# Two-layer graph network on eight cores: each adjacency tile read as two rows of 4 KB per partition instead of one of 8 KB

## The chip, the cores and the metric

The kernel runs on the eight cores of one Trainium2 chip (cores 0 to 3 on one die, 4 to 7 on the other). Every core runs the same program on its own data; nothing is exchanged between them. The metric is the device time of the slowest core in microseconds, as the median of several runs. What the host does before the launch (sorting the inputs into the order in which the cores read them) is not in the time.

## The reference

There are 8192 nodes with 128 features and an adjacency matrix of 8192 x 8192 int32. Two residual layers are computed:

```python
def _L0(x, adj, W, b):                 # 8192 x 128
    a = (adj == 1).astype(x.dtype)
    deg = jnp.sum(a, axis=1, keepdims=True)
    return (jnp.einsum('ij,jf->if', a, x) / deg) @ W.T + b

def _L1(h, adj, W, a):                 # graph attention
    wh = h @ W
    e = wh @ a[:128] + (wh @ a[128:]).T
    e = jnp.where(e > 0, e, 0.2 * e)
    e = jnp.where(adj > 0, e, -9e15)
    return jax.nn.elu(jax.nn.softmax(e, axis=-1) @ wh)

x = x + _L0(relu(layernorm(x)), adj, L0_W, L0_b)
x = x + _L1(relu(layernorm(x)), adj, L1_W, L1_a)
```

The second layer needs the first layer's result for all nodes, so every core reads the whole adjacency matrix (256 MB) for the first layer and keeps only its own 1024 rows' bits for the second.

## The kernel before

The host cuts the adjacency matrix into 256 tiles of 512 x 512 int32, 1 MB each, in the order in which the core needs them; in memory a tile is 128 rows of 8 KB, one after another, one row for each partition. The core's sixteen blocks of target nodes take 16 tiles each. A tile passes through four stages:

- **SP** issues the tile's load (L327) into one of the six buffers of `adj_in`. Ahead of load g it waits until VectorE has read tile g-6 (L323), and, for the core's own 32 tiles (steps 32 to 63), until ScalarE has read it too (L325). The loads of x go out between the first tiles (L321), in the same queue. The last tile alone is loaded as two halves (L331), each 4 KB from each partition's row of 8 KB.
- **VectorE** compares the tile with 1 and writes 0 or 1 in fp16 into one of the four `eq` buffers (L632). It waits for the whole tile: one semaphore for each buffer of the ring, raised to 16 times the number of its loads.
- **ScalarE** turns the core's own tiles into gates (L399, `gt`), which VectorE packs into bits (L640).
- **TensorE** multiplies the 16 pieces of 128 x 128 of a tile with the features and a column of ones (L866), which adds up sums and degrees in PSUM over a block's 16 steps.

Between these steps each engine does, in an order written out by hand, what belongs to the block before (layer norm, logits, exponentials) and, from step 64 on, the units of the attention (unpack a mask L724, weights L736 on VectorE, eight products L897 on TensorE). The order is the same on each run: every engine has its own list, and semaphores tie the lists together. After the last tile some chain of VectorE, TensorE and ScalarE work is left, which ends in three stores.

Where the change is: the load at L327, the last tile's two loads at L331, and the host's arrangement of `in_adj`.

Of the kernel before, what the change touches and what calls it, by code (L numbers as in the profile page):

```python
# [25 lines left out]
P = 128  # L26
CORES = 8
BLOCKS = 16
# [19 lines left out]
def two_layer_gnn(nc, x, adj, par, out):  # L48
    D = par.shape[2]
    TJ = x.shape[0] // (BLOCKS * P * D)  # L50
    STEPS = adj.shape[0]
    TILE = adj.shape[2]
    HALVED = [STEPS - 2, STEPS - 1]
    HALF_TILE = TILE // 2
    BLK = TJ * P
# [12 lines left out]
    ADJ_RING, EQ_RING, GT_RING, PROB_RING, Y_RING = 6, 4, 2, 2, 4  # L68
# [5 lines left out]
    LAST = BLOCKS - 1  # L74
    assert TILE == TJ * BLK and STEPS == BLOCKS * CHUNKS and D == P and OWN == 2

# [6 lines left out]
    N = len(parts)  # L83
    HALF = WHOLE
    step0 = [sum(n for _, _, n in parts[:p]) for p in range(N + 1)]

    def tiles_of(p):
# [34 lines left out]
    with ctx:  # L122
        def sb(name, shape, dt):
            return ctx.enter_context(nc.sbuf_tensor(name, shape, dt))
# [4 lines left out]
        def sem(name):  # L129
            return ctx.enter_context(nc.semaphore(name))  # L130

        xs = sb("xs", [P, JT, D], F32)
        h = sb("h", [P, JT, HW], F16)
        adj_in = sb("adj_in", [P, ADJ_RING, TILE], I32)
        eq = sb("eq", [P, EQ_RING, TILE], F16)
        gt = sb("gt", [P, GT_RING, TJ, BLK], U8)
# [67 lines left out]
        def strip_tiles(b):  # L204
            return b * PER_BANK, min((b + 1) * PER_BANK, OWN_TILES)
# [22 lines left out]
        adj_loaded = [sem(f"adj_loaded{r}") for r in range(ADJ_RING)]  # L228
# [66 lines left out]
        def own_steps_upto(g):  # L295
            return len([s for s in OWN_STEPS if s <= g])

        def eq_wait(engine, g, half=0):

            engine.wait_ge(eq_made, g + len([h for h in HALVED if h < g]) + half + 1)  # L300
# [4 lines left out]
        @block.sync  # L305
        def _(sp):
            def load_x(q):

                n = X_PARTS[q]
                first = sum(X_PARTS[:q])  # L310
                size = n * TJ * D
                sp.dma_start(xs[:, first * TJ:(first + n) * TJ, :].rearrange("p t d -> p (t d)"),
                             x[first * TJ * D * P:(first * TJ * D + size) * P].rearrange("(p f) -> p f", p=P)
                             ).then_inc(x_loaded[q], 16)

            load_x(0)
            sp.dma_start(par_s[:].rearrange("p k f -> p (k f)"), par.rearrange("p k f -> p (k f)")).then_inc(par_loaded, 16)
            load_x(1)
            for g in range(STEPS):
                for q in X_BEFORE.get(g, []):  # L320
                    load_x(q)  # L321
                if g >= ADJ_RING:
                    eq_wait(sp, g - ADJ_RING)  # L323
                    if own_steps_upto(g - ADJ_RING):
                        sp.wait_ge(gt_made, own_steps_upto(g - ADJ_RING))  # L325
                if g < STEPS - 1:
                    sp.dma_start(adj_in[:, g % ADJ_RING], adj[g]).then_inc(adj_loaded[g % ADJ_RING], 16)  # L327
                else:
                    for half, loaded in enumerate([adj_loaded[g % ADJ_RING], last_loaded]):
                        part = slice(half * HALF_TILE, (half + 1) * HALF_TILE)  # L330
                        sp.dma_start(adj_in[:, g % ADJ_RING, part], adj[g][:, part]).then_inc(loaded, 16)  # L331
            for b in range(STRIP_BANKS):
                lo, hi = strip_tiles(b)
                sp.wait_ge(out_made, b + 1)
                sp.dma_start(out[:, lo:hi, :], rest_own[:, lo:hi, :]).then_inc(out_stored, 16)
            sp.wait_ge(out_stored, 16 * STRIP_BANKS)
# [25 lines left out]
        def _(act):  # L362
# [39 lines left out]
            def take_sums(p):  # L402
                if p >= 1:
                    act.wait_ge(x1_made, 2 * p)
                for k in range(parts[p][1]):
                    if k < parts[p][1] - 1:
                        act.wait_ge(agg_done, sum(n - 1 for _, n, _ in parts[:p]) + k + 1)
                    else:
                        act.wait_ge(eq_used, step0[p + 1])
                    nc.scalar.activation(agg_raw[:, k, :], agg_ps[:, bank_of(p, k), 0:HW],  # L410
                                         ACT.Copy).then_inc(agg_taken, 1)
# [136 lines left out]
        def _(dve):  # L548
# [73 lines left out]
            def equal(g, halves=(0, 1)):  # L622
# [4 lines left out]
                for half in halves:  # L627
                    part = slice(half * HALF_TILE, (half + 1) * HALF_TILE) if g in HALVED else slice(0, TILE)
                    if g == STEPS - 1 and half == 1:
# [204 lines left out]
        def _(pe):  # L834
# [17 lines left out]
            def aggregate(p, s):  # L852
# [5 lines left out]
                width = tiles * P  # L858
                columns = TILE // width
                for i in range(tiles):  # L860
# [159 lines left out]
```

## Time and profile before

| | |
|---|---|
| Time, median of 3 runs | 837.48 us (836.88 to 839.98) |
| Profiled execution, its own time | 841.08 us |
| Its span on the slowest core (core 1) | 839.3 us (cores: 833.7 to 839.3) |
| TensorE matmul busy | 653.0 us (78%) |
| VectorE busy | 552.4 us (66%) |
| ScalarE busy | 267.3 us (32%) |
| DMA traffic | 274.35 MB, mean 327 GB/s |

The span runs from the first to the last instruction of the slowest core; the profiled execution's own time has 1.8 us around it and is 3.6 us over the median of the three runs. Engine shares are averages over the whole span. The DMA line of the page tells how busy the core's sixteen DMA engines are in each fortieth of the span, the line under it how many GB/s they moved. A packet is one contiguous piece that one DMA engine moves; each DMA also ends with one very short packet on each engine, which raises the semaphore.

### The profile page before, as it was taken

What the parts mean: (1) busy time and instruction counts of PE and PEld (TensorE: products, weight loads), DVE (VectorE), ACT (ScalarE), POOL (GpSimd) and SP (SyncE); (2) the same over time, 40 slices, a digit from 0 to 9 for tenths busy, and PEclk for the clock granted to TensorE, in tenths of its full rate; (3) what the DMA queues carried; (4) which work ended last, traced back from release to release, by engine and by line L of the source; (5) the groups of instructions that cost most, each with busy time, mean ns of one, the idle gap of its engine ahead of it and who ended that gap; (6) DMA issues with size and microseconds to landing.
All of it is one profiled execution on the core that took longest, in us unless ns stands there. A gap on an engine that the chain in (4) does not pass through costs nothing.

```text
span 839.3 us, 13493 instructions; the slowest of 8 cores (833.7 to 839.3 us)
## 1 busy us (share of the span) xinstructions
PE 653.0 (78%) x5358; PEld 544.6 (65%) x5358; DVE 552.4 (66%) x1137; ACT 267.3 (32%) x465; POOL 25.4 (3%) x28
## 2 busy tenths in 40 slices
PE   3997656756769887887978888877886868877886
PEld 2886544644658776775867767665665657756775
DVE  6775546776676767666675666756556567667767
ACT  4682218879730301203030120301212031223454
POOL 0001000000000000000000000000000000100000
PEclk9999999998999999999999989999999999999999
DMA  8999999998999999999999999999999999999991
GB/s 269 337 339 332 338 337 343 333 339 298 314 345 342 344 324 335 343 337 340 333 341 339 341 331 341 341 337 331 344 343 337 335 339 340 330 343 337 344 317 44
DMA packets 38366, 274.35 MB, mean 327 GB/s; under 512 B 4256, under 2 KB 4640, under 8 KB 5280
## 3 DMA queue, kind: packets, MB, share of 16 engines
q1 hardware_dynamic: 38304, 273.50, 96.7%
q8 instruction: 42, 0.69, 0.3%
q14 instruction: 20, 0.16, 0.1%
HBM read 272.96 MB, written 0.52 MB: 326 GB/s over the span
## 4 chain that ended last, share of the span: by engine, by line
DMA 77%; DVE 10%; ACT 5%; PE 4%; issue 2%; SPq 1%; DVEq 0%; ACTq 0%
DMA adj_in<-in_adj 77%; DVE eq L632 7%; PE agg_ps L866 3%; ACT gt L399 2%; DVE xs L663 2%; ACT L399 1%; DVE stats L669 1%; ACT L441 0%; PE side_ps L848 0%; ACT y L431 0%; PE strip_ps L840 0%; SPq L327 0%; PE strip_ps L897 0%; ACT y L452 0%; PE strip_ps L848 0%
## 5 line engine op out<-in xcount | busy, mean ns | idle before, releaser
L866 PE MATMUL agg_ps<-h,eq 128*128 128x257 f16 x4096 | 517.1, 282 | 161.9 <-DVE eq L632 156.9
L866 PEld LDWEIGHTS agg_ps<-h,eq 128*128 128x128 f16 x4096 | 400.1, 101 | 265.9 <-DVE eq L632 193.3
L632 DVE TENSOR_SCALAR eq<-adj_in 128x2048 f16<-128x2048 int32 (+1 forms) x258 | 315.0, 1221 | 236.1 <-DMA adj_in<-in_adj 230.8
L410 ACT ACTIVATE agg_raw<-agg_ps 128x257 f32<-128x257 f32 x63 | 23.4, 385 | 349.7 <-PE agg_ps L866 348.3
L897 PE MATMUL strip_ps<-y,prob 128*128 128x129 f32 x1024 | 124.9, 275 | 2.5 <-DVE prob L736 1.4
L897 PEld LDWEIGHTS strip_ps<-y,prob 128*128 128x128 f32 x1024 | 119.4, 192 | 4.0 <-issue 1.7
L736 DVE SCALAR_TENSOR_TENSOR prob<-r_row,g_col,mask 128x1024 f32<-128x1024 f32 (+1 forms) x66 | 82.5, 1252 | 2.9 <-issue 0.7
L399 ACT ACTIVATE gt<-adj_in,cst 128x2048 uint8<-128x2048 int32 x32 | 62.5, 1994 | 37.0 <-DMA adj_in<-in_adj 37.0
L422 ACT ACTIVATE rstd<-mean_var,cst 128x4 f32<-128x4 f32 (+2 forms) x22 | 6.5, 296 | 113.7 <-DVE mean_var L672 113.7
L355 POOL TENSOR_TENSOR xs<-xs,par_s 128x512 f32<-128x512 f32 x16 | 20.2, 1263 | 690.8 <-DVE xs L663 630.1
L663 DVE SCALAR_TENSOR_TENSOR xs<-agg_raw,scale_deg,xs 128x128 f32<-128x128 f32 x126 | 36.8, 348 | 1.5
L431 ACT ACTIVATE y<-xs,shift,rstd 128x128 f32<-128x128 f32 x63 | 26.5, 485 | 24.5 <-DVE shift L573 24.5
L441 ACT ACT_TABLE_LOAD x22 | 28.2, 1283 | 1.4 <-DVE v_col L712 1.0
L422 ACT ACT_TABLE_LOAD x21 | 26.9, 1283 | 0.4
L377 ACT ACTIVATE normed<-xs,shift,rstd 128x128 f32<-128x128 f32 x64 | 26.2, 483 | 0.4 <-DVE shift L573 0.4
L640 DVE SCALAR_TENSOR_TENSOR gt<-gt 128x256 int32<-128x256 int32 x32 | 13.5, 422 | 12.2 <-ACT gt L399 12.1
L452 ACT ACTIVATE y<-y 128x128 f32<-128x128 f32 x60 | 19.5, 391 | 0.6
L724 DVE TENSOR_SCALAR mask<-bits 128x256 int32<-128x256 int32 x64 | 18.3, 287 | 1.7 <-ACT r_row L467 1.7
L712 DVE CUSTOM_DVE_ANT_0 junk<-y,wa_row 128x128 f32<-128x128 f32 x64 | 15.3, 288 | 6.1 <-ACT y L431 6.0
L840 PE MATMUL strip_ps<-ident,normed 128*128 128x128 f32 x64 | 11.4, 307 | 7.3 <-ACT normed L377 7.3
L563 DVE BATCH_NORM_STATS2 stats<-xs 128x6 f32<-128x128 f32 x64 | 13.1, 277 | 5.8 <-DMA xs<-in_x 5.7
L669 DVE BATCH_NORM_STATS2 stats<-xs 128x6 f32<-128x128 f32 x64 | 14.6, 283 | 0.8
(90 smaller groups left out, 188.1 us busy)
## 6 DMA issues: line engine op xcount, KB each, us to landing
adj_in<-in_adj SPq DMA_DIRECT2D x255, 1024.0 KB, 17.4
xs<-in_x SPq DMA_DIRECT2D x3, 1024.0 KB, 18.5
xs<-in_x SPq DMA_DIRECT2D x2, 512.0 KB, 6.2
adj_in<-in_adj SPq DMA_DIRECT2D x2, 512.0 KB, 14.1
out_rows<-adj_in SPq DMA_DIRECT2D x2, 192.0 KB, 1.9
par_s<-in_par SPq DMA_DIRECT2D x1, 320.0 KB, 6.1
out_rows<-adj_in SPq DMA_DIRECT2D x1, 128.0 KB, 1.8
```

Source lines behind the costliest of these rows:

```text
L377: last = nc.scalar.activation(normed[:, c % 2, k, :], xs[:, j, :], ACT.Identity, bias=shift[:, j:j + 1], scale=rstd[:, j:j + 1])
L399: nc.scalar.activation(gt[:, n % GT_RING].rearrange("p k f -> p (k f)"), adj_in[:, g % ADJ_RING], ACT.Sigmoid, bias=gate_bias, scale=GATE) ...
L410: nc.scalar.activation(agg_raw[:, k, :], agg_ps[:, bank_of(p, k), 0:HW], ACT.Copy).then_inc(agg_taken, 1)
L422: nc.scalar.activation(rstd[:, js[0]:js[-1] + 1], mean_var[:, js[0]:js[-1] + 1, 1], ACT.Sqrt, bias=eps).then_inc(std1_made, 1)
L431: last = nc.scalar.activation(y[:, y_of(j), 0:D], xs[:, j, :], ACT.Relu, bias=shift[:, j:j + 1], scale=rstd[:, j:j + 1])
L441: nc.scalar.activation(g_col[:, js[0]:js[-1] + 1], v_col[:, 0:len(js)], ACT.Exp, bias=g_bias, scale=1.0 - LEAK).then_inc(g_made, 1)
L632: nc.vector.tensor_scalar(eq[:, g % EQ_RING, part], adj_in[:, g % ADJ_RING, part], 1.0, None, ALU.is_equal).then_inc(eq_made, 1)
L663: last = nc.vector.scalar_tensor_tensor(out=xs[:, j, :], in0=sums[:, k, half * D:(half + 1) * D], scalar=scale_deg[:, k:k + 1], in1=xs[:, ...
L669: last = nc.vector.bn_stats(stats[:, j, :], xs[:, j, :])
L736: nc.vector.scalar_tensor_tensor(out=prob[:, slot, own], in0=r_row[:, own], scalar=g_col[:, n:n + 1], in1=mask[:, slot].rearrange("p b f - ...
L866: mm = nc.tensor.matmul(agg_ps[:, bank_of(p, i), 0:HW], eq[:, g % EQ_RING, k * width + i * P:k * width + (i + 1) * P], h[:, s * columns + ...
L897: mm = nc.tensor.matmul(strip_out(i), prob[:, n % PROB_RING, i * P:(i + 1) * P], y[:, y_of(n), :], start=(n == 0 and i % PER_BANK == 0), s ...
```

## The change

Each tile of 1 MB is stored by the host as two halves of 512 KB, one behind the other: first the first 4 KB of all 128 partitions, then the second 4 KB of all 128. The load of a tile is still one DMA into the same buffer, but its source is a pattern of two rows for each partition, 4 KB each, 512 KB apart; in the buffer they lie side by side as before. The last tile's two loads now read 512 KB in one piece each; before, they read 4 KB of every 8 KB. Which data are loaded, the ring, the semaphores and their counts, and the order of the instructions on every engine are the same as before; SP's load changes its form from 128 x 2048 to 128 x 2 x 1024 elements.

```diff
-    TILE = adj.shape[2]
+    TILE = 2 * adj.shape[3]
...
                 if g < STEPS - 1:
-                    sp.dma_start(adj_in[:, g % ADJ_RING], adj[g]).then_inc(adj_loaded[g % ADJ_RING], 16)
+                    sp.dma_start(adj_in[:, g % ADJ_RING].rearrange("p (h f) -> p h f", h=2),
+                                 adj[g].rearrange("h p f -> p h f")).then_inc(adj_loaded[g % ADJ_RING], 16)
                 else:
                     for half, loaded in enumerate([adj_loaded[g % ADJ_RING], last_loaded]):
                         part = slice(half * HALF_TILE, (half + 1) * HALF_TILE)
-                        sp.dma_start(adj_in[:, g % ADJ_RING, part], adj[g][:, part]).then_inc(loaded, 16)
+                        sp.dma_start(adj_in[:, g % ADJ_RING, part], adj[g][half]).then_inc(loaded, 16)
...
         in_maps.append({"in_x": np.concatenate([part.reshape(-1) for part in parts]),
-                        "in_adj": ordered.reshape(BLOCKS * BLOCKS, P, tj * blk), **shared})
+                        "in_adj": np.ascontiguousarray(
+                            ordered.reshape(BLOCKS * BLOCKS, P, 2, tj * blk // 2).transpose(0, 2, 1, 3)), **shared})
```

On SP's list, from the second load of x to the end of the program, the loads of the tiles stand where they stood:

```order
 L312 DMA xs<-in_x 128x2048
-L327 DMA adj_in<-in_adj 128x2048 x2
+L327 DMA adj_in<-in_adj 128x2x1024 x2
 L312 DMA xs<-in_x 128x2048
-L327 DMA adj_in<-in_adj 128x2048 x251
-L331 DMA adj_in<-in_adj 128x1024 x2
-L335 DMA out_rows<-adj_in 128x384 x2
-L335 DMA out_rows<-adj_in 128x256
+L327 DMA adj_in<-in_adj 128x2x1024 x251
+L332 DMA adj_in<-in_adj 128x1024 x2
+L336 DMA out_rows<-adj_in 128x384 x2
+L336 DMA out_rows<-adj_in 128x256
```

Only the form of the 255 loads has changed (the lines behind them are one further down in the file); no load has moved.

## Rows read from the trace of the kernel before

**Rows 1.** The page: chain that ended last; DMA share and rate in forty slices.
```profile
DMA  8999999998999999999999999999999999999991
GB/s 269 337 339 332 338 337 343 333 339 298 314 345 342 344 324 335 343 337 340 333 341 339 341 331 341 341 337 331 344 343 337 335 339 340 330 343 337 344 317 44
...
DMA 77%; DVE 10%; ACT 5%; PE 4%; issue 2%; SPq 1%; DVEq 0%; ACTq 0%
```

**Rows 2.** The waits in 220 to 800 us: engine, line, releaser, us in total, times, longest.
```profile
DVE eq L632 <- DMA adj_in<-in_adj: 181.4, 132, 3.2
...
SPq L327 <- DVE eq L632: 498.9, 183, 5.2
```

**Rows 3.** Busy time by stretch, core 0, then core 1; last two columns DMA share, GB/s.
```profile
core 0: us, PE busy (x) PEld busy (x) DVE busy (x) ACT busy (x) POOL busy (x), PEclk, DMA share, GB/s
...
220.00:800.00 580.00, 473.90 (x3961) 398.74 (x3959) 383.69 (x682) 114.44 (x237) 17.90 (x12) 0.98 1.00 338
...
core 1: us, PE busy (x) PEld busy (x) DVE busy (x) ACT busy (x) POOL busy (x), PEclk, DMA share, GB/s
...
40.00:60.00 20.00, 18.83 (x167) 17.15 (x166) 15.36 (x47) 15.20 (x37) 0.00 (x0) 1.00 1.01 339
...
260.00:280.00 20.00, 18.40 (x163) 16.34 (x160) 12.60 (x14) 2.83 (x5) 0.00 (x0) 1.00 0.99 344
...
300.00:320.00 20.00, 17.59 (x152) 15.00 (x149) 11.82 (x12) 0.00 (x0) 0.00 (x0) 1.00 1.01 320
...
220.00:800.00 580.00, 469.69 (x3919) 395.19 (x3920) 381.36 (x679) 112.71 (x231) 17.90 (x12) 0.98 1.00 338
```

**Rows 4.** DMA of the whole span (page): packets by size; the SP queue's packets, MB, share.
```profile
DMA packets 38366, 274.35 MB, mean 327 GB/s; under 512 B 4256, under 2 KB 4640, under 8 KB 5280
...
q1 hardware_dynamic: 38304, 273.50, 96.7%
...
adj_in<-in_adj SPq DMA_DIRECT2D x255, 1024.0 KB, 17.4
```

**Rows 5.** DMA of core 1 in 220 to 800 us, the same columns.
```profile
DMA packets 26899, 196.17 MB, mean 338 GB/s; under 512 B 2985, under 2 KB 2985, under 8 KB 2985
...
q1 hardware_dynamic: 26856, 195.56, 99.6%
```

**Rows 6.** DMA of core 1 in 818 to 820 us, then in 821 to 823 us.
```profile
DMA packets 51, 0.25 MB, mean 125 GB/s; under 512 B 6, under 2 KB 6, under 8 KB 35
...
q1 hardware_dynamic: 51, 0.25, 30.0%
...
DMA packets 28, 0.10 MB, mean 49 GB/s; under 512 B 4, under 2 KB 4, under 8 KB 28
...
q1 hardware_dynamic: 28, 0.10, 12.0%
```

**Rows 7.** Core 1's busy time in 808 to 810 us; its DMA in 812 to 814; core 4's busy time there.
```profile
808.00:810.00 2.00, 2.00 (x20) 1.96 (x20) 1.86 (x6) 0.00 (x0) 0.00 (x0) 1.00 1.01 365
...
DMA packets 105, 0.60 MB, mean 301 GB/s; under 512 B 12, under 2 KB 12, under 8 KB 51
...
q1 hardware_dynamic: 105, 0.60, 101.5%
...
812.00:814.00 2.00, 1.27 (x13) 0.99 (x11) 1.02 (x3) 0.74 (x4) 0.00 (x0) 1.00 0.97 328
```

**Rows 8.** The tile `in_adj`: SP's issue durations (ns, least/median/most) and landing times.
```profile
L327 SPq DMA_DIRECT2D adj_in<-in_adj x255: 327/328/695, 2.6 to 806.1; - x128
...
DMA to landing us min/median/max: 7.0/17.4/31.3
```

**Rows 9.** The last work in order of time on VectorE: start, duration, idle before.
```profile
816.37 1.23 DVE L632 TENSOR_SCALAR eq<-adj_in 128x2048 f16<-128x2048 int32 x1 [1.79 <-DMA adj_in<-in_adj]
...
823.28 0.69 DVE L632 TENSOR_SCALAR eq<-adj_in 128x1024 f16<-128x1024 int32 x1
...
824.55 0.68 DVE L632 TENSOR_SCALAR eq<-adj_in 128x1024 f16<-128x1024 int32 x1
```

**Rows 10.** The waits of SP's queue over the whole span.
```profile
SPq L325 <- ACT gt L399: 90.3, 32, 7.2
```

## The prediction

> **What bounds the kernel now.** I read the chain of waits first, then the DMA line of the page beside the waits, then packets. The chain that ended last is 77% DMA, and the sixteen DMA engines are 90% busy or more in nearly every fortieth of the span at 330 to 345 GB/s [rows 1]. VectorE, the first to touch a tile, waits 181.4 us for loads in 220 to 800 us, while SP waits 498.9 us there for buffers to come free [rows 2]: the queue is always full, and the DMA share is 1.00 at a rate of 338 GB/s [rows 3]. A tile takes 17.4 us from issue to landing [rows 4] and one is done every 3.10 us (1.0486 MB / 338 GB/s), so 5.6 of the six buffers are under way. TensorE has room: 470 of those 580 us. So the time is, nearly, bytes over rate, and the whole question is what the rate does when a row is 4 KB.
>
> The rate has two possible owners. One is the engine: a fixed time for each packet and a time for each byte. The other is whatever the cores read from. For this I work out what a packet takes. In 220 to 800 us there are 26,856 packets on SP's queue, 2,985 of them short, so 23,871 rows of 8 KB; 99.6% of 16 x 580 us is 9,243 us, or 387 ns a row [rows 5]. At the end, when loads run out, rows go faster. In 821 to 823 us 24 rows of 4 KB (28 packets less 4 short) take 12.0% of 32 us, 160 ns each, with the short ones at nothing; in 818 to 820 us 29 rows of 4 KB and 16 of 8 KB take 9.6 us, which leaves (9.6 - 29 x 0.160) / 16 = 310 ns for one of 8 KB [rows 6]. So an engine can move 8 KB in 310 ns, and in the middle needs 387: it stands still for 77 ns a row. Cores 0 and 1 have 338 GB/s alike, at a share of 1.00 [rows 3]; the same row of the other six cores has 338 or 339. I read this as a limit outside the engine: the engines wait for data, with 20% in hand.
>
> **The change part by part.**
>
> *Twice the packets.* 255 tiles x 128 rows are 32,640 rows of 8 KB; they become 65,280 of 4 KB, and SP's queue 38,304 + 32,640 = 70,944 packets instead of 38,304 [rows 4]. One engine moves 255 x 8 = 2,040 of the old rows. At the engine's own pace two rows of 4 KB cost 2 x 160 - 310 = 10 ns more than one of 8 KB; over 2,040 rows that is 20 us (8 ns and 16 us are as good a reading of rows rounded like these). With 77 ns of standing still behind each row to take it up, I put it at 0. If that cover is gone, 16 to 20 us.
>
> *Other places.* Two rows that an engine takes in turn now lie 512 KB apart, and a row's end is a jump twice as often. No row shows this pattern, so I bound it. Below: at 310 ns instead of 387 the stream would be 20% shorter, 161 us; I leave this end out, because the best 20 us of the stretch run at 344 GB/s [rows 3], 2% over the mean, and 2 us at best at 365 [rows 7]. Above: in 812 to 814 us rows of 4 KB run beside rows of 8 KB at full load. 105 packets, 12 short, 39 of 4 KB and 54 of 8 KB, fill 101.5% of 32 us [rows 7]; with 387 ns for the 8 KB rows the others took (32.5 - 20.9) / 39 = 297 ns, far over half of 387. Taken for all rows it would be 2 x 297 - 387 = 207 ns x 2,040 = 420 us. But those rows were every other 4 KB of the tile, which the change does away with, and core 4 at the same time moved 328 GB/s at a share of 0.97 [rows 7], so I leave that end out too. Between them the nearest row is the steady one, 338 GB/s: I take 0, and keep for the range the best and worst 20 us, 344 and 320 GB/s [rows 3].
>
> A rule speaks against the change: the Trainium skill, "DMA: Bandwidth & Descriptors", in "Latency and other measured facts", has copies at a row pitch of 512 KiB at 207 GB/s where a padded pitch gives 214. By that the stream would be 3.4% longer, an estimated 28 us. The rows of before don't settle it: in the old layout the rows of partitions p and p + 64 of one tile were 512 KB apart already and were read by the same DMA, within the 338 GB/s.
>
> *SP's issue.* A load's issue takes 328 ns, 695 at most [rows 8]. With twice the rows, say twice: 0.7 us of each 3.10 us. SP waits 498.9 us in 183 waits [rows 2], 2.7 us each, so this is hidden: 0. At the start twelve loads follow each other without a wait, six of them tiles; the last would go out some 2 us later, under a landing time that reaches 31.3 us [rows 8]: 0 again. Were SP late, the price would be these 2 us, once.
>
> *The last tile* now reads 512 KB in one piece. By the 297 ns above against 193, an engine's 16 rows could gain 1.7 us. But VectorE's last wait for a load ends at 816.37, and both last halves' compares stand behind other work of VectorE [rows 9]. So 0, at best -1.7.
>
> *What is late next.* Were the rate higher, TensorE would come up: it is busy 18.83 of 20 us at 40 to 60, 18.40 at 260 to 280 [rows 3], so a gain of up to 6% meets no wall but in the first 80 us. Were it lower, a little would be hidden: SP waits 90.3 us for ScalarE's gates [rows 10], and in two fortieths of 21 us the rate falls to 298 and 314 [rows 1]; (40 + 24) / 338 of 21 us are 4 us lost to that already, which a slower stream would not lose again.
>
> The sum: 0 + 0 + 0 + 0, on an execution of 841.08 us with a span of 839.3, so 841 us again. The median of the runs is 3.6 us lower, and a time is measured like that median: I predict 837 us.
>
> **The rivals.** *The rate rises.* Shorter rows from two places share the source more evenly, and part of the 77 ns goes. For: it is standing time, a fifth of a row, and the rate swings from 320 to 344 GB/s over 20 us on one pattern. Against: all eight cores sit on the same 338, as at a cap. Price: 273.5 MB at 338 GB/s are 809 us. At 344, the best 20 us, they are 795; at 347, a third of the way to the 365 of the best 2 us, 788. So 14 to 21 us less, 816 to 823 us. One measured case points there: the Trainium skill, "DMA: Bandwidth & Descriptors", in "iDMA fabric — 4 AXI ports for 8 engines, asymmetric across TPBs", has DMAs of 1 MiB with 4 KiB rows at about 702 GB/s for the two cores of a pair, and says that these measurements are unchecked. At 351 GB/s for a core I estimate 779 us of stream and 807 us in all; no run here has yet shown such a rate over 20 us.
>
> *The fixed part is not hidden.* An engine's standing still may come in bursts, with all others going at 310 ns; then most rows pay the 10 ns and the bursts stay. Price 16 to 20 us, so 853 to 857 us. It decides if rows of 4 KB come out near (387 + 9) / 2 = 198 ns instead of 193. For: an average of 387 says nothing of how it is spread. Against: the rate is equal on all cores, and so not set by engines.
>
> *The two places collide.* The jump costs more waiting in memory itself, as the 297 ns rows may hint. With the fixed part hidden, at the worst 20 us, 320 GB/s, the stream needs 855 us, 46 more; at 327, a third of the way back, 27 more: 864 us, to 883 at the far end.
>
> *The change doesn't do what it says.* The two rows may be put together again into one packet of 8 KB, since they lie side by side in the buffer. Then packets stay at 38,304 and the time at 837 us; this counts with my forecast.
>
> **How the numbers follow.** Within 0.5% (833 to 842 us), which is about what a measurement of this kernel can tell from no change: 0.37. That is my forecast, with its own range of 833 to 842. The rate rises: 0.34. The fixed part shows: 0.20. The two places collide: 0.09. So faster 0.34, same 0.37, slower 0.29. The range from 811 to 859 us takes in the rise to 349 GB/s (784 us of stream) and the whole of the fixed part with its 2 us of slower issue; outside are the collision at 0.09 and a still larger rise at some 0.08.
>
> **What would show it.** Right: 70,944 packets, a DMA share of 1.00 and 337 to 339 GB/s in 220 to 800 us, 193 ns for each row of 4 KB, a landing time near 17.4 us, and VectorE's waits for loads near 181 us. The rise: over 341 GB/s, a landing time under 17.1 us, shorter waits of VectorE. The fixed part: 330 to 332 GB/s at a share of 1.00 and 197 or 198 ns a row. The collision: under 328 GB/s with longer waits of VectorE, and the source, not the engine, at fault if the last rows of 4 KB still take 160 ns. The forecast is wrong if the rate in that stretch moves by more than 1%, either way, or if SP's issue grows over 3 us, which would starve the queue.

## The result and the profile after

The changed kernel takes 855.26 us (median of 4 runs, 853.88 to 855.85) where the kernel before takes 837.18 (median of 4): a ratio of 1.0198, with a 95% interval of 1.0177 to 1.0220. It is 18.1 us slower. The forecast was 837 us, no change, in a range of 811 to 859 us. The time lies in that range, but no change is not what came: the kernel is slower by far more than its runs scatter. The rival that names this time is the fixed part that is not hidden (853 to 857 us).

The page of the changed kernel, DMA by fortieth, packets and loads, against [rows 1] and [rows 4]:

```profile
span 853.9 us, 13493 instructions; the slowest of 8 cores (845.2 to 853.9 us)
...
DMA  8999999999999999999999999999999999999991
GB/s 261 340 327 337 326 335 330 305 335 306 320 339 322 341 326 334 337 326 340 322 337 332 330 332 323 339 329 331 335 325 342 323 336 327 334 328 337 331 312 56
DMA packets 71006, 274.35 MB, mean 321 GB/s; under 512 B 4256, under 2 KB 4640, under 8 KB 70560
...
q1 hardware_dynamic: 70944, 273.50, 96.5%
...
adj_in<-in_adj SPq DMA_DIRECT2D x255, 1024.0 KB, 17.7
```

The bytes are the same and the engines are as busy, but the rate is lower nearly everywhere. The packets of 8 KB have become packets of 4 KB: 70,944, the number forecast. In the stretch of 220 to 800 us the slowest core (core 0) shows, by busy time, by DMA and by waits (against [rows 3], [rows 5] and [rows 2]):

```profile
220.00:800.00 580.00, 471.09 (x3870) 393.28 (x3868) 375.79 (x666) 110.45 (x222) 17.90 (x12) 0.96 1.00 332
...
DMA packets 49814, 192.47 MB, mean 332 GB/s; under 512 B 2928, under 2 KB 2928, under 8 KB 49772
...
q1 hardware_dynamic: 49772, 191.88, 99.3%
...
DVE eq L633 <- DMA adj_in<-in_adj: 181.1, 133, 2.9
...
SPq L327 <- DVE eq L633: 488.5, 179, 5.1
```

The DMA share is still 1.00 and the rate 332 GB/s instead of 338; all eight cores have this row at 332. 46,844 packets of 4 KB (49,772 less 2,928 short) in 99.3% of 16 x 580 us are 196.7 ns each, so two rows take 393 ns where one of 8 KB took 387. The whole stream of 273.5 MB is 824 us at 332 and 809 at 338: 14.6 us, as much as the two profiled executions differ (855.71 less 841.08). The medians differ by 18.1, because the profiled execution of before was itself 3.9 us over the median; so the change's price can be read as 14.6 to 18.1 us. VectorE waits as long in the stretch as before (181.1 us, before 181.4): it handles fewer tiles in it, and its compare of a tile takes 1.23 us as before.

The averages of 387 and 197 ns hide something. The trace also has the time of each single packet. In this stretch of the kernel before (core 1), 64% of the 23,871 rows of 8 KB took 307 to 312 ns, the pace of the tail in [rows 6], and the others 526 ns on average. In the changed kernel (core 0), 82% of the 46,844 rows of 4 KB took 156 to 162 ns, and the others 361.

### The profile page after: what moved, and what is told of

It is laid out like the page before. It is cut to its first block, busy times and chain, and to the rows that moved or that the text cites. A ratio compares the mean times of both kernels' runs of the same rounds, so it can differ in the third digit from the quotient of the medians.

```text
span 853.9 us, 13493 instructions; the slowest of 8 cores (845.2 to 853.9 us)
## 1 busy us (share of the span) xinstructions
PE 661.5 (77%) x5358; PEld 547.7 (64%) x5358; DVE 553.0 (65%) x1137; ACT 267.1 (31%) x465; POOL 25.4 (3%) x28
## 3 DMA queue, kind: packets, MB, share of 16 engines
q1 hardware_dynamic: 70944, 273.50, 96.5%
## 4 chain that ended last, share of the span: by engine, by line
DMA 73%; DVE 12%; PE 6%; ACT 5%; issue 2%; SPq 1%; DVEq 0%; ACTq 0%
DMA adj_in<-in_adj 73%; DVE eq L633 7%; PE agg_ps L867 5%; ACT gt L400 2%; DVE xs L664 2%; DVE stats L670 1%; SPq L312 1%; ACT L400 1%; ACT L442 0%; ACT y L432 0%; DVE mean_var L673 0%; SPq L327 0%; PE strip_ps L898 0%; ACT y L453 0%; DVE scale_deg L660 0%
## 5 line engine op out<-in xcount | busy, mean ns | idle before, releaser
L867 PE MATMUL agg_ps<-h,eq 128*128 128x257 f16 x4096 | 524.7, 284 | 167.7 <-DVE eq L633 162.3
L670 DVE BATCH_NORM_STATS2 stats<-xs 128x6 f32<-128x128 f32 x64 | 14.6, 283 | 0.8
## 6 DMA issues: line engine op xcount, KB each, us to landing
adj_in<-in_adj SPq DMA_DIRECT2D x255, 1024.0 KB, 17.7
adj_in<-in_adj SPq DMA_DIRECT2D x2, 512.0 KB, 14.8
```

The source lines that it names most:

```text
L670: last = nc.vector.bn_stats(stats[:, j, :], xs[:, j, :])
L867: mm = nc.tensor.matmul(agg_ps[:, bank_of(p, i), 0:HW], eq[:, g % EQ_RING, k * width + i * P:k * width + (i + 1) * P], h[:, s * columns + ...
```

## The experiments

Three theories at the start. **A**: every packet costs a fixed time that nothing hides. **B**: two places 512 KB apart collide in memory. **C**: memory serves short runs worse when the next one lies far away. A's price does not depend on places; B's and C's do. The diffs show only the lines that carry an edit: the first four against the changed kernel, the others against the run that the text names.

**Two rows in one place.** The halves of a partition's row lie 256 bytes apart (a row of 8 KB with a gap in it), so packets stay at 4 KB and the engine reads on:

```diff
-adj[g].rearrange("h p f -> p h f")
+adj[g][:, :, 0:HALF_TILE]              # stored as 128 x 2 x (1024 + 64)
```

> Each partition's two rows of 4 KB lie in one place, only 256 bytes apart, so that an engine reads on through memory but still in packets of 4 KB (70,944 on SP's queue). A, the fixed time of a packet is not hidden: as the changed kernel, 332 GB/s in 220 to 800 us, 853 to 857 us. B, two places 512 KB apart collide in memory: gone here, 338 GB/s, 836 to 840 us. C, memory serves short runs worse when each jump leads far away: near 338 GB/s, 836 to 843 us.

Measured: 853.43 us, ratio 1.0195 (1.0180 to 1.0211) to the kernel before.

**Another distance.** 64 KB of padding behind each half, so 576 KB instead of 512 KB:

```diff
-adj[g].rearrange("h p f -> p h f")
+adj[g][:, 0:P].rearrange("h p f -> p h f")    # stored as 2 x (128 + 16) x 1024
```

> As the changed kernel, but the two halves of a tile are 576 KB apart instead of 512 KB (64 KB of padding behind each half), no power of two. A, fixed time of a packet: 332 GB/s, 853 to 857 us. B, collision at a power of two: 338 GB/s, 836 to 840 us. C, jumps: as the changed kernel, 853 to 857 us.

Measured: 852.52 us, ratio 1.0183 (1.0168 to 1.0198).

**No going to and fro.** Two loads of 512 KB each, one for each half:

```diff
-sp.dma_start(adj_in[...].rearrange("p (h f) -> p h f", h=2), adj[g].rearrange("h p f -> p h f"))
+for half in range(2):
+    ...
+    sp.dma_start(adj_in[:, g % ADJ_RING, part], adj[g][half])
```

> The changed kernel's memory, but each tile loaded by two DMAs of 512 KB, one for each half: an engine then reads four rows of 4 KB that follow each other (16 KB) and does not go to and fro between two places. Packets stay at 4 KB; each tile has 16 more of the short packets that raise a semaphore. A, fixed time of a packet: 853 to 857 us and up to 3 us more for the short packets. B, two places: 836 to 842 us. C, jumps: between, 838 to 848 us. If SP's issues (two a tile) starve the queue, the DMA share falls under 0.99.

Measured: 851.62 us, ratio 1.0167 (1.0146 to 1.0187). The three traces, DMA of the slowest core in 220 to 800 us (two places near each other, padded, two loads):

```profile
q1 hardware_dynamic: 49862, 192.23, 99.3%
```

```profile
q1 hardware_dynamic: 49815, 192.06, 99.3%
```

```profile
q1 hardware_dynamic: 52782, 192.19, 99.8%
```

All three move 192 MB in the stretch, as the changed kernel does, and 195.56 MB is what 8 KB rows moved [rows 5]. With the packets at 4 KB the loss stays, wherever the rows lie: B and C fall as its cause. (A small part of it may still be the places'. The padded distance loses 2.6 us less than the change, the two loads 3.5 less; the intervals of the ratios overlap, but all four times of the padded run lie below all four of the changed kernel, 851.20 to 852.62 against 853.88 to 855.85 us.)

**Rows of 2 KB.** Four rows a partition, from quarters 256 KB apart (the host's side of the edit; the load's pattern has four rows instead of two):

```diff
-ordered.reshape(BLOCKS * BLOCKS, P, 2, tj * blk // 2).transpose(0, 2, 1, 3)
+ordered.reshape(BLOCKS * BLOCKS, P, 4, tj * blk // 4).transpose(0, 2, 1, 3)
```

> Four rows of 2 KB a partition, from quarters 256 KB apart: 136,224 packets on SP's queue. A, fixed time of a packet, nothing of it hidden: three more packets for each old row instead of one, so three times the changed kernel's loss, 837 + 3 x 18 = 891 us (882 to 900), some 315 GB/s. If the standing still hides part of it, or comes up as the limit, less than linear: 860 to 875 us. B, collisions of places: not told apart here, 855 or more. C, jumps: at least three times as many, 890 or more.

Measured: 887.69 us, ratio 1.0608 (1.0591 to 1.0625): 16.9 us for each further packet of a row. Its stretch from 220 to 800 us, busy time, then DMA:

```profile
220.00:800.00 580.00, 457.31 (x3729) 381.35 (x3728) 361.28 (x632) 106.45 (x204) 17.90 (x12) 0.96 0.99 319
...
q1 hardware_dynamic: 92954, 184.62, 99.0%
```

It is nearly linear in packets: 18.1 us for one more a row, 50.6 for three more. (The count expected, 136,224, was 256 short: the last tile's rows were cut too, and the page has 136,480.)

**Rows of 16 KB.** First the base: two tiles in a load, rows of 8 KB, three buffers of two tiles. Then the two tiles' rows of a partition behind each other in memory:

```diff
+if g < STEPS - 2 and g % 2: continue
-sp.dma_start(adj_in[:, g % ADJ_RING], adj[g])
+sp.dma_start(adj_in[:, g % ADJ_RING:g % ADJ_RING + 2], adj[g:g + 2].rearrange("t p f -> p t f"))    # base
+sp.dma_start(adj_in[:, g % ADJ_RING:g % ADJ_RING + 2], adj[g // 2].rearrange("p (t f) -> p t f", t=2))   # rows of 16 KB
```

> The kernel before with two tiles in each load (2 MB, 128 x 2 rows of 8 KB that are 1 MB apart in memory), so three buffers of two tiles; only the last two tiles are loaded as before. Packets stay at 8 KB, with half as many short ones. It is the base for the next run. All theories: 338 GB/s if the queue stays full; a load is issued only when both tiles are free, so two to three loads are under way instead of five to six, and 837 to 845 us are expected, the more the coarser steps show at the start.

> The same, but the two tiles' rows of a partition lie behind each other in memory, so that a packet has 16 KB: 16,512 packets fewer than with rows of 8 KB. A, fixed time of a packet: half a packet less for each 8 KB, so half of the changed kernel's loss comes back as a gain against the paired loads with rows of 8 KB, 7 to 9 us less, some 341 GB/s. C, runs of memory: a gain too, of unknown size. If only the cut into 4 KB is dear and 8 KB is already past the knee: no difference, within 3 us.

Measured: the base 846.81 us, ratio 1.0103 (1.0070 to 1.0135); with rows of 16 KB 842.26, ratio 1.0055 (1.0036 to 1.0075). The base a little later than expected, and the gain 4.6 us where A expected 7 to 9. Slowest core, 20 to 220 and 220 to 800 us, of the base and then of the 16 KB rows:

```profile
20.00:220.00 200.00, 146.82 (x1130) 118.47 (x1130) 125.31 (x303) 122.26 (x172) 6.29 (x5) 0.91 0.99 325
220.00:800.00 580.00, 474.06 (x3921) 402.07 (x3922) 376.49 (x680) 114.75 (x227) 17.93 (x12) 0.96 1.00 338
```

```profile
20.00:220.00 200.00, 148.79 (x1132) 119.29 (x1130) 126.18 (x302) 122.10 (x173) 6.40 (x5) 0.91 0.95 323
220.00:800.00 580.00, 478.02 (x3965) 408.17 (x3965) 381.16 (x688) 117.77 (x234) 17.91 (x12) 0.96 1.00 341
```

Where the queue is full the rate rises to 341 GB/s, A's figure; ahead of 220 us the coarse loads leave the engines without work (a share of 0.95) and nothing is gained.

**Is it the engine's time at all?** A now says that an engine that stands still 77 ns a row on average pays 8 to 10 ns in full. So I gave it work that touches no shared memory: behind each tile's load a copy of 128 packets of 1 KB inside the core's own buffers. Ahead of each copy SP also waits until the copy six tiles earlier has landed.

```diff
+scratch = sb("scratch", [P, ADJ_RING, 2, D], F32)
+    sp.dma_start(scratch[:, g % ADJ_RING], par_s[:, 0:2]).then_inc(extra[g % ADJ_RING], 16)
```

> The kernel before (rows of 8 KB), and behind each tile's load a copy inside the core's own buffers: 128 packets of 1 KB and 16 short ones, 8 and 1 for each engine, which read nothing from the memory that the loads share. An engine needs about 10 + 39 ns for 1 KB by its pace on long rows, so 0.4 us for each tile beside the 2.48 us that eight rows of 8 KB need at its own pace; a tile now takes 3.10 us. A1, an engine's own time adds to its standing still: up to 255 x 0.4 = 100 us more, 920 to 940 us. A2, the engine's standing still takes up any work of its own, and the packets of 4 KB cost time in the memory they read, not in the engine: 837 to 845 us.

Measured: 863.57 us, ratio 1.0327 (1.0271 to 1.0384). Neither: 27 us are paid of 100. Slowest core, 220 to 800 us:

```profile
220.00:800.00 580.00, 456.01 (x3795) 381.83 (x3793) 368.60 (x651) 105.48 (x216) 17.90 (x12) 0.98 1.01 369
```

The sixteen engines now move 369 GB/s, 31 more than before, in the same busy time. So they did have room, as the prediction had read from 387 against 310 ns; room for bytes. The packets' own times show where it came from: the copies' packets took 46 ns each, and the time of a row of 8 KB over 309 ns fell from 77 ns on average to 45.

**As many packets, hardly any bytes.** The same copy with 64 bytes a packet, 0.11 us of an engine's time a tile:

```diff
-sp.dma_start(scratch[:, g % ADJ_RING], par_s[:, 0:2])
+sp.dma_start(scratch[:, g % ADJ_RING], par_s[:, 0, 0:16])
```

> As the run with the copies of 1 KB, but the copy behind each tile's load has 128 packets of 64 bytes: 8 for each engine and tile, as many as the change adds, and a short one, none of them reading the shared memory. By the pace of long rows (10 ns fixed) some 0.11 us of an engine's time a tile, 28 us in all; the change adds 8 x 10 ns a tile, 20 us in all, and lost 18. A1, the change's loss is the engine's own fixed time, whatever the packet does: about as large a share is paid here, 855 to 862 us. A2, an engine's own work is mostly taken up (the copies of 1 KB cost 27 of 100 us), and the packets of 4 KB are dear because each is a load from memory: 838 to 846 us.

Measured: 854.34 us, ratio 1.0218 (1.0192 to 1.0245). A quarter of the engine's time of the 1 KB copies, and 18.7 of their 26.7 us. Its DMA in 220 to 800 us, slowest core:

```profile
q1 hardware_dynamic: 52757, 193.52, 100.6%
```

This is where the number of packets came up as the quantity: 9 a tile and engine in both. The rows of 8 KB are as late as without copies here, 76 ns on average over 309.

**Spread out, and in lumps.** The two loads of 512 KB with a copy of 128 x 512 bytes behind each; and the paired loads of 8 KB rows with one of 128 x 2 KB behind each pair:

```diff
+sp.dma_start(scratch[:, g % ADJ_RING, half], par_s[:, half])     # behind each half
+sp.dma_start(scratch[:, slot], par_s[:, 0:4])                    # behind each pair
```

> The two loads of 512 KB a tile, each followed by a copy of 128 packets of 512 bytes inside the core's own buffers: by the pace of long rows 2 x (8 x 30 + 9) ns, 0.5 us of an engine's time a tile, 127 us in all, in two places instead of one. To be set against the two loads without copies, 851.6 us. A1, work that is spread out is taken up less than work in one lump: clearly over a quarter is paid, 895 us or more. A2, the engine's own work is taken up by the same share wherever it stands: 27% or 34 us, 880 to 892 us.

> The paired loads with rows of 8 KB (846.8 us), and behind each load of two tiles a copy with 128 packets of 2 KB: by the pace of long rows 8 x 88 + 9 ns, 0.71 us for two tiles, 90 us of an engine's time in all, in half as many places as with the copies of 1 KB. A1, what counts is how work is spread: less than a quarter is paid, 850 to 865 us. A2, the same share as with the copies of 1 KB: 27% or 24 us, 868 to 875 us.

Measured: 894.82 us (ratio 1.0719, 1.0678 to 1.0761) and 864.53 (1.0344, 1.0310 to 1.0380). Over its own base (14.6 us above the kernel before) the first pays 44.6 us for 18 packets a tile and engine, over its own (9.9 us) the second 19.0 for 4.5: the spread run fell on the border between its two theories, the other at the upper end of the first one's range. Place may explain both, but so do packets, without a second rule: at 8 ns the 18 are 36.7 us and the 4.5 are 9.2, and what is left, 7.9 and 9.8 us, is 10% and 12% of the time that the copies' bytes take at 310 ns for 8 KB (79 us in either run, and in the run with 1 KB, where 8.3 us are left: 11%). In the spread run SP had only 33 us of waits for buffers left in the stretch, so part of its loss may be SP's.

**The test of that.** A copy in 512 packets of 64 bytes: as much of an engine's time as the copies of 1 KB, but 33 packets instead of 9:

```diff
-sp.dma_start(scratch[:, g % ADJ_RING], par_s[:, 0:2])
+sp.dma_start(scratch[:, g % ADJ_RING, :, 0:16], par_s[:, 0, :].rearrange("p (k f) -> p k f", k=4)[:, :, 0:16])
```

> The kernel before, and behind each tile's load a copy inside the core's own buffers of 512 packets of 64 bytes: 32 for each engine and tile and one short one. At 11 ns each that is 0.36 us of an engine's time a tile, as much as with 8 copies of 1 KB (0.38 us), but 33 packets instead of 9. P, what is paid is a time for each packet, about 8 ns whatever it carries, while the bytes of a copy are nearly all taken up: 33 x 8 ns x 255 tiles = 67 us, 895 to 910 us. T, what is paid is a share of an engine's time: as with the copies of 1 KB, 27 us, 860 to 870 us.

Measured: 904.98 us, ratio 1.0804 (1.0778 to 1.0830), 67.3 us over the kernel before: P, and T is out. Its DMA and SP's waits in 220 to 800 us, slowest core:

```profile
q1 hardware_dynamic: 115361, 185.79, 103.2%
...
SPq L330 <- DVE eq L641: 149.6, 159, 3.4
```

The packets' times add up to more than the engines' whole time, so neighbouring packets overlap a little: in the trace a packet of 64 bytes takes 11 ns, of which 8 were paid. The engines do not lack work: a load lands 13.0 us after its issue, and a tile takes 3.5 us, so three to four loads are under way. SP, whose loads now take 2.4 us to issue, still waits 150 us for buffers: the loss is not SP's.

**A version for it.** Rows of 16 KB with eight tile buffers instead of six:

```diff
-ADJ_RING, EQ_RING, GT_RING, PROB_RING, Y_RING = 6, 4, 2, 2, 4
+ADJ_RING, EQ_RING, GT_RING, PROB_RING, Y_RING = 8, 4, 2, 2, 4
```

> The paired loads with rows of 16 KB (842.3 us), with eight tile buffers instead of six, so four pairs: a load of two tiles can be issued while three others are in use. P, fewer packets pay 8 ns each: against the kernel before 4.5 packets less a tile, 4.5 x 8 ns x 255 = 9 us, if the coarse loads (847 us with rows of 8 KB) cost no more with the larger ring: 827 to 833 us. If the coarse steps cost what they did with six buffers, 838 to 844 us.

Measured: 835.79 us (10 runs) against 837.66 (13 runs), ratio 0.9973 (0.9960 to 0.9987): 0.3% faster than the kernel before, but 3 us over P's range and 2 under the other. Slowest core:

```profile
20.00:220.00 200.00, 149.21 (x1162) 121.20 (x1162) 128.94 (x309) 125.70 (x175) 6.29 (x5) 0.92 1.00 340
220.00:800.00 580.00, 480.51 (x3963) 408.43 (x3964) 378.42 (x683) 116.19 (x237) 17.92 (x12) 0.96 1.00 340
```

The larger ring fills the stretch ahead of 220 us (323 with six buffers, 340 here). The rest of the 9 us is missing in the steady rate, 340 where 8 ns a packet would give 342. What eight buffers alone would do with rows of 8 KB was not run, so the gain is not shown to be the longer rows'.

What a packet costs, by run. "More" is packets for each engine and tile over the base, time is the loss over the same base, and ns is the loss over 255 tiles and those packets:

| run | packet | more | loss us | ns each |
|---|---|---|---|---|
| the change | 4 KB load | 8 | 18.1 | 8.9 |
| 256 bytes apart | 4 KB load | 8 | 16.4 | 8.0 |
| padded | 4 KB load | 8 | 15.5 | 7.6 |
| two loads | 4 KB load, short | 9 | 14.6 | 6.3 |
| quarters | 2 KB load | 24 | 50.6 | 8.3 |
| 64 bytes | own copy, short | 9 | 18.7 | 8.2 |
| 512 x 64 bytes | own copy, short | 33 | 67.3 | 8.0 |
| rows of 16 KB | 16 KB load | -4 | -4.6 | 4.5 |

## Why the prediction was wrong

**The step that failed** is the first of the change's parts, "Twice the packets". Its size was right: 10 ns (or 8) for a second packet, 16 to 20 us in all, and 18.1 came. Wrong was "With 77 ns of standing still behind each row to take it up, I put it at 0". The 77 ns are an average over unequal rows, and do not stand behind each: of the rows of 8 KB 64% went at 307 to 312 ns with nothing behind them, and all the waiting was in the other third. So a second packet's fixed time found no cover on most rows, and where rows were late it did not shorten the wait either: the time over the engine's own pace was 77 ns for each 8 KB before and 75 with rows of 4 KB (two times 37), and so 7 to 9 ns a packet were paid (14.6 to 18.1 us over 2,040). The standing still took up nine tenths of the bytes of the copies and next to nothing of any packet's fixed time. That engines stand still on average does not say that every kind of work fits into it.

**The rival that held** has the right time, the right rate (330 to 332 GB/s) and the right packet time (197 or 198 ns; 196.7 measured). Its reason is borne out too, by the times of the single packets: most rows go at the engine's own pace, two of 4 KB at 159 ns take 9 ns more than one of 8 KB at 309, and the waiting stays. It is one row in three that is late, on every core. For each 8 KB loaded, the time over the engine's own pace is 77 ns with rows of 16 KB or 8 KB, 75 with 4 KB and 70 with 2 KB. What I held against it, "the rate is equal on all cores, and so not set by engines", was no argument: with 4 KB packets all cores have 332 alike. Nor is 338 GB/s a cap under which a slower stream would wait less: in the run with 512 packets of 64 bytes the loads moved 311 GB/s, and a row still waited 80 ns on average. What makes a row late is not shown.

**Other places.** Put at 0, and not far from it: rows 256 bytes, 512 KB and 576 KB apart lose 16.4, 18.1 and 15.5 us, so the places are worth some 3 us. The collision at 27 us or more is out, and so are the 297 ns of the last tile's rows in [rows 7] as a measure of 4 KB rows in general. At the very end the rows run at the engine's pace again. The changed kernel, 836 to 838 us:

```profile
DMA packets 22, 0.09 MB, mean 43 GB/s; under 512 B 4, under 2 KB 4, under 8 KB 21
...
q1 hardware_dynamic: 21, 0.07, 8.6%
```

17 rows in 8.6% of 32 us are 162 ns, as 160 in [rows 6]. The Trainium skill's rule on a row pitch of 512 KiB ("DMA: Bandwidth & Descriptors", "Latency and other measured facts") would have made the padded run faster than the changed kernel by an estimated 28 us; it is 2.7 us faster.

**The rate rises.** Out: no 4 KB run came over 332 GB/s in the stretch. The Trainium skill's case of 1 MiB loads with 4 KiB rows at about 702 GB/s for a pair ("DMA: Bandwidth & Descriptors", in "iDMA fabric — 4 AXI ports for 8 engines, asymmetric across TPBs"), 351 for a core, is not what this kernel's cores reach: 332 with 4 KB, 338 with 8 KB, 341 with 16 KB.

**SP's issue.** Right, at 0: a load takes 40 ns longer to issue (328 ns in [rows 8]), not twice as long, and SP still waits 488.5 us for buffers in the stretch.

```profile
L327 SPq DMA_DIRECT2D adj_in<-in_adj x255: 367/368/4157, 2.6 to 818.6; - x128
```

**The last tile**, also put at 0: its two loads land after 14.8 us (14.1 before), so there is no gain to see.

**The marks.** Packets, DMA share, rate and packet time told the cases apart as foreseen. VectorE's waits did not: 181.1 us of the same 580 us, since a slower stream also brings fewer tiles into the window. Nor did the landing time (17.7 us, before 17.4). The rate moved 1.8%, which is the mark the prediction named for being wrong.

## What to carry to other kernels

In a stream of loads that fills the DMA queue, count packets: here each one more, of an engine's share of a tile, cost about 8 ns (6.3 to 8.9 by run), though the engines stood still a fifth of the time; from 16 KB to 2 KB a packet the rate fell from 341 to 319 GB/s. An average of 387 ns does not say that each packet has room: look at the times of single packets, where two thirds had none. And standing still is not free room for everything: before booking a cost under it, ask whether the trace shows that kind of work being hidden there, and if not, take the price, not 0, as the middle of the range. Longer rows raise the steady rate, but they only pay if the loads keep the ring full: with six buffers rows of 16 KB took 842 us against 837.

## What had not been expected of the hardware

Packets that touch no shared memory cost the stream the same 8 ns as packets that load: 9 of 64 bytes a tile and engine cost 18.7 us, 33 cost 67.3. Bytes copied inside a core's own buffers in the same queue cost about a tenth of their time: the engines went to 369 GB/s in all beside the loads. The two kinds of copy took an engine about the same time a tile, 8 packets of 1 KB and 32 of 64 bytes at 0.37 and 0.35 us by the packets' own times, but only the first made the loads' rows less late: 45 ns on average over 309, against 80. Why other bytes shorten an engine's waits and packets do not is not shown by these traces; that would need the inside of a DMA engine.
